# First attention layer: another PSUM bank for the second part of W1's product, and z's halves taken first in their step

**Trace summary.** One profiled execution on the slowest core, in us unless ns is written; L12 is line 12 of the kernel. 1 busy time (PEld: TensorE's weight loads), 2 busy tenths in 40 slices (PEclk: granted clock), 3 DMA queues, 4 the chain that ended last, 5 costly groups with the idle time before them and its releaser, 6 DMA issues. The chain is left out here.

```text
span 3989.3 us, 88645 instructions
## 1 busy us (share of the span) xinstructions
PE 3574.6 (90%) x30931; PEld 3065.0 (77%) x30931; DVE 2496.3 (63%) x6703; ACT 2733.0 (69%) x6945; POOL 1580.2 (40%) x1904
## 2 busy tenths in 40 slices
PE   5999999999999847489999999999999977987989
PEld 4888888888888733378888888888888857987989
DVE  4566666666666549745555555555555546688866
ACT  6878788788888648356666666666666643387767
POOL 4667667667677613023333343333333320000000
PEclk8999999999999979899999999999999988998999
DMA  2011010010110021600110000000000014432333
GB/s 73 20 36 34 28 41 28 31 39 28 33 36 23 25 70 59 205 21 30 34 32 28 28 28 28 28 28 28 28 28 28 23 46 143 143 117 80 121 106 118
DMA packets 178714, 209.35 MB, mean 52 GB/s; under 512 B 13153, under 2 KB 151137, under 8 KB 178274
## 3 DMA queue, kind: packets, MB, share of 16 engines
q1 hardware_dynamic: 178274, 203.68, 15.9%
HBM read 133.37 MB, written 70.25 MB: 51 GB/s over the span
## 5 line engine op out<-in xcount | busy, mean ns | idle before, releaser
L1111 POOL TENSOR_TENSOR a_probs<-a_exps,a_inv_sums 128x512 f32<-128x512 f32 x512 | 536.4, 1048 | 804.0 <-DVE a_inv_sums L1084 799.5
L677 POOL TENSOR_TENSOR a_probs<-a_exps,a_inv_sums 128x512 f32<-128x512 f32 x512 | 542.8, 1065 | 382.6 <-DVE a_inv_sums L640 380.8
L989 ACT ACTIVATE a_exps<-a_ps_scores,a_minus_max 128x256 f32<-128x256 f32 x1024 | 481.1, 480 | 181.7 <-DVE a_minus_max L1067 181.7
L624 DVE CUSTOM_DVE_ANT_0 a_scores_masked<-a_ps_scores,a_minus_mask 128x256 f32<-128x256 f32 x1024 | 391.2, 419 | 337.8 <-PE a_ps_scores L411 245.3
L537 ACT ACTIVATE a_exps<-a_scores_masked,a_minus_max 128x256 f32<-128x256 f32 x1024 | 516.4, 511 | 58.2 <-DVE a_minus_max L624 57.2
L975 ACT COPY a_pT<-a_ps_pT 128x512 f32<-128x512 f32 x512 | 302.3, 590 | 293.6 <-PE a_ps_pT L930 286.8
L531 ACT COPY a_pT<-a_ps_pT 128x512 f32<-128x512 f32 x512 | 300.3, 587 | 140.7 <-PE a_ps_pT L448 137.6
L930 PE MATMUL a_ps_pT<-c_ident,a_probs 128*128 128x128 f32 x2048 | 324.1, 281 | 35.2 <-ACT a_pT L975 35.0
L1067 DVE TENSOR_REDUCE a_minus_max<-a_ps_scores 128x2 f32<-128x512 f32 x512 | 343.9, 675 | 4.1 <-PE a_ps_scores L895 3.0
L448 PE MATMUL a_ps_pT<-c_ident,a_probs 128*128 128x128 f32 x2048 | 324.8, 285 | 0.0
L930 PEld LDWEIGHTS a_ps_pT<-c_ident,a_probs 128*128 128x128 f32 x2048 | 224.2, 141 | 121.1 <-issue 84.9
(11 more groups left out here) (347 smaller groups left out, 12279.7 us busy)
## 6 DMA issues: line engine op xcount, KB each, us to landing
a_ctx<-in_ctx SPq DMA_DIRECT2D x64, 256.0 KB, 3.2
x<-a_x_new SPq DMA_DIRECT2D x64, 256.0 KB, 2.1
xn<-a_xn_new SPq DMA_DIRECT2D x64, 256.0 KB, 2.1
f1u_xT_hi<-xT_dram SPq DMA_DIRECT2D x64, 256.0 KB, 2.7
f1u_xT_lo<-xT_dram SPq DMA_DIRECT2D x64, 256.0 KB, 3.0
a_x<-in_x SPq DMA_DIRECT2D x32, 256.0 KB, 3.7
a_x_res<-in_x SPq DMA_DIRECT2D x32, 256.0 KB, 3.0
f0u_xn<-xn SPq DMA_DIRECT2D x16, 512.0 KB, 3.9
```

The source lines that it names most:

```text
L624: nc.vector.tensor_tensor_reduce(out=scores_masked[:, s % MB, qt, :], in0=ps_scores[s % SC][:, qt, :], in1=minus_mask[:, qt, :], scale=1.0 ...
L677: nc.gpsimd.tensor_tensor(probs[:, (STEPS * b.n + s - 1) % PB], exps[:, r % EB], inv_sums[:, r % SB, :].unsqueeze(2).broadcast_to([P, TT, S]),
L989: nc.scalar.activation(exps[:, s % EB, qt, :], ps_scores[s % SC][:, qt, :], ACT.Exp, bias=minus_max[:, s % SB, qt:qt + 1], scale=1.0, accu ...
L1111: nc.gpsimd.tensor_tensor(probs[:, r % PB], exps[:, r % EB], inv_sums[:, r % SB, :].unsqueeze(2).broadcast_to([P, TT, S]), ALU.mult).then_ ...
```

**Timings so far.**

| | before |
|---|---|
| time, median of 3 runs | 3983.48 us (3979.08 to 3983.84) |
| the profiled execution: its own time / span of its profile | 3991.03 us / 3989.3 us |
| TensorE busy over the span | 3574.6 us (90%) |
| ScalarE / VectorE / GpSimd busy over the span | 2733.0 / 2496.3 / 1580.2 us |
| 40 to 1385 us (first attention layer): TensorE / ScalarE / VectorE / GpSimd busy | 1275.7 / 1085.5 / 841.5 / 914.5 us of 1345 |
| granted TensorE clock in that stretch, as a share of full speed | 0.98 |

**Computes.**

```python
def _L0_xattn_ref(q, k, v, time_lengths, mask, Wq, Wk, Wv, Wd, W1, b1, W2, b2, g1, be1, g2, be2):
    ...
    score = jnp.einsum('bhqd,bhkd->bhqk', qh, kh) / scale + mask
    attn = jax.nn.softmax(score, axis=-1)
    z = jnp.einsum('bhqk,bhkd->bhqd', attn, vh)
    z = z.transpose(0, 2, 1, 3).reshape(B, S, D)
    z = z @ Wd
    x = layernorm(z, g1, be1) + q
    ff = jax.nn.relu(x @ W1 + b1) @ W2 + b2
    return layernorm(ff + x, g2, be2)

    x = x + jnp.tanh(g_xattn[0]) * _L0_xattn_ref(_layernorm(x, axis=-1), ctx_1024, ctx_1024, ...)
```

**Modification.** H1 moves from bank 1 to bank 2. In the bodies of ScalarE and VectorE the copy of z's high half and the subtraction for its low half move ahead of the outlet of the same step (step 6: XT; step 14: X5), on VectorE also ahead of the reciprocal.

```diff
-    granules = [(0, "H1", -2, 1), (1, "H2", -2, 0), (2, "H3", -2, 1), (3, "CT", 1, 2), (3, "Y", -2, 0), (4, "Y", -2, 0),
+    granules = [(0, "H1", -2, 2), (1, "H2", -2, 0), (2, "H3", -2, 1), (3, "CT", 1, 2), (3, "Y", -2, 0), (4, "Y", -2, 0),
                 (5, "XT", 1, 1), (6, "Y", -2, 0), (7, "O", -1, 2), (8, "Y", -2, 0), (9, "Q", 1, 1), (11, "K", 1, 0),
                 (13, "X5", -1, 2), (14, "V", 1, 0), (15, "H0", -1, 1)]
...
                     for s in range(STEPS):
-                        for slot, m, off in outlets:
-                            if slot == s and b.on(off) and m not in ("V", "O", "Y"):
-                                outlet(b, m, off)
                         exists, r = step(b, s - LAG - 3)
                         if exists and r % HPT == HPT - 1:
...
                             nc.scalar.copy(zT[0][:, z, :], ps_z[:, 0:S]).then_inc(z_hi_done, 1)
+                        for slot, m, off in outlets:
+                            if slot == s and b.on(off) and m not in ("V", "O", "Y"):
+                                outlet(b, m, off)
                         exists, r = step(b, s - LAG)
...
                         maximum(b, s)
+                        exists, r = step(b, s - LAG - 3)
+                        if exists and r % HPT == HPT - 1:
+                            z, off = r // HPT, -1 if s < LAG + 3 else 0
+                            dve.wait_ge(z_hi_done, b.at(off)(ZT, z + 1))
+                            nc.vector.tensor_tensor(zT[1][:, z, :], ps_z[:, 0:S], raw(zT[0][:, z, :]),
+                                                    ALU.subtract).then_inc(z_done, 1)
                         for slot, m, off in outlets:
                             if slot == s and b.on(off) and m not in ("O", "Y"):
                                 outlet(b, m, off)
...
                             nc.vector.reciprocal(inv_sums[:, r % SB, :], sums[:, r % SB, :]).then_inc(inv_done, 1)
-                        exists, r = step(b, s - LAG - 3)
-                        if exists and r % HPT == HPT - 1:
-                            z, off = r // HPT, -1 if s < LAG + 3 else 0
-                            dve.wait_ge(z_hi_done, b.at(off)(ZT, z + 1))
-                            nc.vector.tensor_tensor(zT[1][:, z, :], ps_z[:, 0:S], raw(zT[0][:, z, :]),
-                                                    ALU.subtract).then_inc(z_done, 1)
                         background(b, s)
```

**Forecast.** TensorE was taken to set the pace in the first attention layer (busy 1275.7 of 1345 us). Terms: 40 + 16 + 8 - 8 - 10 = 46 us, so 3983.5 becomes about 3938 us, between 3920 and 3964.

**Outcome.** Run time went down by 1.2%.

The changed kernel takes 3935.3 us (median of 4 runs, 3931.87 to 3939.42) against 3983.66 us before; the ratio is 0.988, with a 95% interval of 0.9863 to 0.9897. That is 48.4 us less.

The account below looks back on a forecast made before the run.

Parts of the forecast that it names:

- a clear gain: Whole kernel: from 3983.5 to about 3938 us; chance of faster by over 0.2% put at 0.89.
- H1's wait: First attention layer: TensorE's wait at H1 for VectorE's h_lo of H0 goes away, 39.9 us over 32 batches.
- The wait of the output product O for z's low half: First layer: O's 16.1 us wait goes away, as z_lo comes about 0.7 us earlier, ahead of XT.
- The slow matmuls behind H1's wait: First layer: matmuls 0.21 us apart against 0.12 elsewhere; fewer waits spare some, an estimated 8 us in all.
- X5's outlet in step 14 later: Step 14: x5T about 0.37 us later behind z's copy, so a new 0.25 us wait per batch, 8 us.
- the 2 us that would have made the kernel slower: Delayed x5T costs 2 us or more a batch, clock falling each time: about 3992 us; chance of slower 0.04.
- Y's (W2's product's) second part waiting 0.3 us for H3: Slots 0 to 3: ScalarE hardly undercuts TensorE's 10.5 us, so Y may wait behind H3, 10 us in all.

**Why the prediction was right.**

The forecast was 3938 us and a clear gain; 3935.3 us were measured. The main cause is H1's bank. H1, the second part of W1's product, shared a PSUM bank with H0, the part one slot ahead of it, and TensorE's rows show 1.22 us of idle time in nearly every batch until VectorE had read H0 out. With H1's bank changed alone, and z's order as before, the kernel took 3921.2 us against 3984.5 us: more than the whole measured gain.

Term by term:

- H1's wait, forecast at 40 us from the idle time of TensorE's rows: right, and slightly too small. H1 starts 1.47 us earlier behind H0 in every undisturbed batch, about 47 us in 32. The idle time counts from the modelled end of the matmul before, and without the wait H1 starts 0.25 us before that end; the weight loads, whose own wait for H0's low half was 47.6 us in the kernel before, had the whole of it.
- The wait of the output product O for z's low half, forecast as 16 us saved because z's low half would come 0.7 us earlier: this is the term that failed. O did start 0.78 us earlier, but the scores of steps 8 and 9 come right behind it and need the maxima of step 7. Before, they had those only just in time: their weight load already waited 0.26 us for them, which TensorE's matmul rows do not show. Now the scores wait 1.11 us, and start 0.26 us later than before. Taking z first in step 6 alone, with H1 in its old bank, gave 3996.9 us against 3983.2: a loss of 14 us, about 7 from a batch that is 0.24 us longer and the rest, as its profile has it, from three more batches with slow matmuls.
- Why the scores come later and not just as late: z's low half ahead of the reciprocal (of the softmax sums) puts GpSimd's multiplication by it, the probabilities, 0.26 us later, and a tiny VectorE maximum (one element in each partition) that stands ahead of the maxima is held until GpSimd's instruction ends; it took 0.52 us instead of 0.19. With the reciprocal moved ahead of z's low half in step 6 it took 0.16 us, and the changed kernel went from 3935.3 to 3925.4 us.
- The slow matmuls behind H1's wait, forecast at 8 us: right in kind, too small. In eight of the 27 batches from the fifth on in the profile before, TensorE fell to 1.2 GHz behind that wait (granted clock 0.59 in the 4.2 us behind it, against 1.00 in an undisturbed batch), and each took 1.6 us more, 12.8 us together; after the change none of the 27 did, nor with H1's bank changed alone. So in that execution the wait had cost about a quarter more than its own 47 us.
- X5's outlet in step 14 later, because z's copy now goes ahead of it, forecast as a new wait of 0.25 us of H0: right, 0.24 us in the trace, and 7.5 us more in all. It did not grow to the 2 us that would have made the kernel slower.
- Y's (W2's product's) second part waiting 0.3 us for H3 because ScalarE would be full in slots 0 to 3, forecast at 10 us: wrong. After the change no matmul row of Y shows a wait for an H part, and its weight loads show 0.4 us in all; all that follows H1 keeps its shift of about 0.98 us up to the next XT.

So the total is right partly by luck, because errors cancelled: 16 us of gain that turned into 8 us of loss stand against a wait of 10 us that did not come, 7 us more at H1 and 5 us more from the clock.

The two halves do not add up by their separate results, because the slow matmuls go away with either of them (with z's order, by its step 14): H1's bank alone gains 63 us, z's order alone 5 us, both together 48. Counted on top of the new bank, z's order costs 14 us.

**What to carry to other kernels.**

A wait is worth its recorded time only if the next instruction behind it on the same engine is not held by a chain of its own: before counting it, look at what the following two or three instructions wait for and when that was ready, even where their matmul rows show no wait. The waits of the weight loads are worth reading beside those of the matmuls: here they held both what the forecast missed at the scores (0.26 us) and what it left out at H1 (47.6 us for 39.9). Put granules that follow each other closely in different banks, and take the one whose last user was read out longest ago. Before an instruction is moved ahead on an in-order engine, list what is pushed back behind it, the small ones too: here moving the reciprocal of 0.15 us back ahead took back 0.40 of the 0.52 us a batch that z's order had cost.

**What the runs showed of the hardware.**

A VectorE maximum of two SBUF operands of one element in each partition took 0.16 us when GpSimd was idle and 0.52 us when GpSimd's 1.04 us multiplication, which reads SBUF, ran beside it; in 29 of 32 batches after the change it ended 0.01 to 0.02 us behind GpSimd's. z_lo, which reads PSUM, took 0.40 us beside the same GpSimd instruction and 0.42 us without it.

TensorE's clock did not answer to the sum of the waits: in the kernel before, the waits of H1, O, the scores and H0 came to 67.5 us, and in eight of the 27 batches from the fifth on matmuls at 1.2 GHz followed H1's wait of 1.22 us; with z first in both steps and H1 in its old bank, the waits of H1, the scores and H0 came to 85.8 us, and no batch had them. With z first in step 6 alone O's wait of 0.54 us was gone, H1's was 1.22 us as before, and eleven batches had them. In the two kernels with z first in step 14 and H1 in its old bank, H0 waited 0.25 us and started 4.4 us ahead of H1, H1 waited 1.06 us, and none had them. Whether it is the shorter wait, the one ahead of it or the changed length of the batch that keeps the clock up is open.
